# Transposing by 32x32 squares with longer runs in memory, new work orders, and one transfer queue: a transformer layer on one core

## The chip, the core and the metric

The kernel runs on one core of one Trainium2 chip. The core has five instruction streams: TensorE (PE, with its weight loads PEld), VectorE (DVE), ScalarE (ACT), GpSimd (POOL) and SyncE (SP), and 16 DMA engines that move data between its on-chip memory (SBUF, 128 partitions) and device memory. TensorE writes into PSUM, in banks of 512 float32 per partition. The metric is the device time of one execution in microseconds, the median of the runs.

## The reference

For 16 rows (batch entries) of 1024 tokens of 256 values, in float32:

```python
xn = layernorm(x)                                  # per token, over 256 values
q, k, v = xn @ Wq, xn @ Wk, xn @ Wv                # Wq, Wk, Wv: 256x256
weights = softmax(causal(q @ k.T / 16))            # 1024x1024 per row
attn = weights @ v
p = sigmoid(xn @ expert_sel.T)                     # 16 experts, the best 4 are kept and normalised
ffn = sum over the chosen experts of (relu(xn @ keys[e]) @ values[e]) * gate[e]
out = x + attn + ffn
```

## The kernel before

All matmuls are float32 in three terms: every operand is split into a rounded part (`_hi`) and the rest (`_lo`), and hi*hi, hi*lo and lo*hi are summed in PSUM. ScalarE rounds (`copy` into `*_hi`), VectorE, and for half of the expert units GpSimd, subtracts (`*_lo`).

The work of one row is cut into pieces with two-letter names. The order of all pieces is written out by hand, as strings: `FRONT` and `FIRST` for row 0, `ROW` for every later row, and in the last row `ROW` with a tail of six pieces. A `+` after a name means the next row's piece and a `-` the row's before; `WORK` is the flattened list. Every engine walks the same list and does its part of each piece it has a part in, so the list is the queue of each engine, in order, and an engine that waits in one piece holds up its later ones.

The pieces that matter here:

- `S i` scores of 128 queries against their keys (TensorE; then VectorE masks the diagonal and takes the maximum), `E i` exponential (ScalarE, L603), `I i` reciprocal, `Z i` scaling (ScalarE), `TP i` transposition inside 32x32 squares (VectorE, L810), `PW i` four DMAs of 32 partitions each out to a scratch in device memory (SP, L468), `PR i` one DMA back (SP, L473), which brings each square to its place in the full transpose, `PH i` rounding (ScalarE, into `pt_hi`), `PL i` the rest (VectorE, `pt_lo`, L815), `A i` probabilities times values (TensorE, L1039 to L1041). i runs from 0 to 7, and the width is (i+1)*128.
- `TV h`, `TW h`, `TR h`, `TH h`, `TL h` are the same route for the normalised input of the next row, in two halves; `M`, `N` its statistics and normalisation; `F`, `FH`, `FL` sums of input halves and their split (`ts_hi`, `ts_lo`); `XL` the load of a row's input (1 MB).
- `P g n` seven products for each of four groups of experts (TensorE, L1082 to L1084); between them `K` (seed), `W` and `O` (ScalarE keeps a sum, tile `kept`) and `Y`, `J` (VectorE adds). `P g 3` waits for `O g`. `U` relu and gate, `H` and `L` its split, `D` the down product (TensorE, L1103 to L1107).
- `V`, `Q` values and queries of the next row, `C` choice of experts, `G` and `GW` the gates out to a scratch (SP waits until they have landed), `GS u` two DMAs that spread a unit's gates over the partitions (SP).
- `R k` adds the residual, `RS k` stores a quarter of the output, `XR k` loads the next residual.

`XL`, `RS` and `XR` are issued by ScalarE (`load_row`, `store`, `next_residual`) in its own queue; all other transfers by SP. A `pt_hi` buffer is one deep: `PH i` also waits for `A` of the piece before. In the scratch (`square_dram`) the before kernel's runs are one square line long (32 floats, 128 bytes) on the way out and 512 bytes on the way back:

```python
to = square_dram[slot, 0:tiles * BANDS, :, a].rearrange("g i k -> i g k")
sp.dma_start(to, of[band].rearrange("i (g k) -> i g k", k=SQUARE))
```

Of the kernel before, what the change touches and what calls it, by code (L numbers as in the profile page):

```python
# [51 lines left out]
L5 D4 GS8 U6 P14 TR+0 J1 Z4 TP4 N+2 D5 H6 P21 TV+1 K2 PH3 PW4 L6 S5 TW+1 PL3 TH+0 TL+0 P26 PR4 D6 W2 E5 I5 Z5 U7 GS9
H7 L7 P22 U8 TP5 A3 H8 PH4 GS10 S6 P25 TR+1 PW5 P27 PL4 L8 O2 E6 PR5 D7 TH+1 Y2 P23 GS11 U9 U10 H9 TL+1 GS12 D8 V+3
V+1 I6 H10 L9 GS13 P24 F+ V+7 J2 Z6 V+4 TP6 A4 V+6 U11 L10 V+2 V+5 V+0 D9 P31 K3 C+0 D10 P36 H11 PH5 P32 C+1 L11 C+2
C+3 U12 S7 W3 H12 P35 P37 PW6 FH+2 FH+1 L12 O3 D11 PL5 Y3 D12 P34 GS14 FL+2 FL+1 FH+3 P33 E7 FL+3 FH+4 FL+4 U13 PR6
G+ I7 U14 GS15 H13 L13 Q+1 XL++ A5 H14 PH6 J3 Z7 GW+ U15 D13 GS+0 GS+1 H15 GS+2 L14 TP7 PL6 Q+0 L15 PW7 D14 R2 D15
# [1108 lines left out]
```

## Time and profile before

| | |
|---|---|
| median of 3 runs | 1383.16 us (1382.39 to 1385.94) |
| the profiled execution | 1383.56 us |
| its span in the profile | 1381.5 us |
| TensorE busy | 1311.9 us, 95% |
| VectorE busy | 1156.4 us, 84% |
| ScalarE busy | 696.9 us, 50% |
| mean busy share of the DMA engines, by the queues | 58.2% SP's, 11.8% ScalarE's |

The span runs from the first to the last instruction; 2.06 us of the profiled execution lie around it. Busy time of TensorE is modelled at the ends of its pipelined matmuls. Rows of the profile name an instruction by its line, engine, operation, destination and sources; the bracket at the end of a row is the engine's idle time ahead of it and what ended that.

### The profile page before, as it was taken

To read this page: it belongs to the slowest core of one execution; us is meant where nothing else is said; L and a number is where in the kernel's file an instruction comes from. 1 tells how busy PE (TensorE), PEld (TensorE's weight loads), DVE (VectorE), ACT (ScalarE), POOL (GpSimd) and SP (SyncE) were. 2 spreads that over 40 slices of the span, in tenths; PEclk is the share of its full clock that TensorE was granted. 3 is DMA by queue.
4 is the path that set the end of the run, shared out by engine and by line. 5 is a ranking of instruction groups with operands and counts; after the bars stand their busy time and mean duration, and the time that the engine had idled before them with its cause. 6 is when DMAs were issued, how large, how long until landed. Compare 5 with 4: busy or idle time off the path is not lost.

```text
span 1381.5 us, 24577 instructions
## 1 busy us (share of the span) xinstructions
PE 1311.9 (95%) x8491; PEld 1201.7 (87%) x8491; DVE 1156.4 (84%) x2564; ACT 696.9 (50%) x1394; POOL 232.9 (17%) x179
## 2 busy tenths in 40 slices
...
DMA packets 632316, 230.13 MB, mean 167 GB/s; under 512 B 441473, under 2 KB 599169, under 8 KB 632193
## 3 DMA queue, kind: packets, MB, share of 16 engines
q1 hardware_dynamic: 582864, 180.33, 58.2%
q10 hardware_dynamic: 49328, 48.24, 11.8%
...
## 4 chain that ended last, share of the span: by engine, by line
PE 54%; DMA 18%; DVE 13%; SPq 7%; ACT 4%; issue 3%; ACTq 0%; POOL 0%; DVEq 0%
DMA prob<-square_scratch 10%; SPq L468 6%; PE ps L959 5%; PE ps L960 5%; PE ps L961 5%; PE ps_acc L1103 5%; PE ps_acc L1105 5%; PE ps_acc L1107 5%; DMA square_scratch<-prob 5%; PE ps L1082 5%; PE ps L1083 5%; PE ps L1084 5%; PE ps_acc L1039 3%; PE ps_acc L1041 3%; PE ps_acc L1040 3%; DVE ts_lo L778 3%
## 5 line engine op out<-in xcount | busy, mean ns | idle before, releaser
L551 POOL TENSOR_TENSOR h_lo<-hid,h_hi 128x512 fp32r<-128x512 f32 x128 | 177.3, 1385 | 991.4 <-ACT h_hi L565 991.4
L1103 PE MATMUL ps_acc<-dn_hi,h_hi 128*128 128x256 f32 x1024 | 289.5, 283 | 1.8 <-POOL h_lo L551 1.1
L1107 PE MATMUL ps_acc<-dn_hi,h_lo 128*128 128x256 f32 x1024 | 289.7, 283 | 0.0
L1105 PE MATMUL ps_acc<-dn_lo,h_hi 128*128 128x256 f32 x1024 | 289.6, 283 | 0.0
L1103 PEld LDWEIGHTS ps_acc<-dn_hi,h_hi 128*128 128x128 f32 x1024 | 195.3, 191 | 9.6 <-POOL h_lo L551 1.5
L1105 PEld LDWEIGHTS ps_acc<-dn_lo,h_hi 128*128 128x128 f32 x1024 | 195.6, 191 | 6.5
L1107 PEld LDWEIGHTS ps_acc<-dn_hi,h_lo 128*128 128x128 f32 x1024 | 195.7, 191 | 0.0
L565 ACT ACTIVATE h_hi<-hid 128x512 fp32r<-128x512 f32 x256 | 159.9, 625 | 57.4 <-DVE hid L835 57.4
L1039 PE MATMUL ps_acc<-v_hi,pt_hi 128*128 128x256 f32 x576 | 167.3, 290 | 18.4 <-DVE pt_lo L815 18.4
L603 ACT ACTIVATE prob<-ps,neg_max 128x128 f32<-128x128 f32 (+7 forms) x128 | 94.9, 742 | 172.9 <-DVE pt_lo L815 93.8
L1041 PE MATMUL ps_acc<-v_hi,pt_lo 128*128 128x256 f32 x576 | 166.1, 288 | 0.0
L1040 PE MATMUL ps_acc<-v_lo,pt_hi 128*128 128x256 f32 x576 | 166.0, 288 | 0.0
L815 DVE TENSOR_TENSOR pt_lo<-prob,pt_hi 128x128 fp32r<-128x128 f32 (+7 forms) x128 | 96.5, 754 | 65.4 <-ACT pt_hi L565 65.3
L565 ACT ACTIVATE pt_hi<-prob 128x128 fp32r<-128x128 f32 (+7 forms) x128 | 87.3, 682 | 119.1 <-DMA prob<-square_scratch 99.9
L1039 PEld LDWEIGHTS ps_acc<-v_hi,pt_hi 128*128 128x128 f32 x576 | 113.3, 197 | 25.4 <-DVE pt_lo L815 22.3
L959 PE MATMUL ps<-xt_hi,q_hi 128*128 128x512 f32 (+4 forms) x384 | 132.0, 344 | 0.7 <-DVE plus_space L821 0.4
L960 PE MATMUL ps<-xt_lo,q_hi 128*128 128x512 f32 (+4 forms) x384 | 131.9, 343 | 0.0
L961 PE MATMUL ps<-xt_hi,q_lo 128*128 128x512 f32 (+4 forms) x384 | 131.5, 342 | 0.0
L835 DVE SCALAR_TENSOR_TENSOR hid<-ps,gates 128x512 f32<-128x512 f32 x128 | 88.0, 687 | 38.1 <-PE ps L1084 29.0
L610 ACT ACTIVATE prob<-prob,row_inv 128x128 f32<-128x128 f32 (+7 forms) x128 | 99.0, 773 | 37.1 <-DVE row_inv L856 37.1
L1040 PEld LDWEIGHTS ps_acc<-v_lo,pt_hi 128*128 128x128 f32 x576 | 113.4, 197 | 2.8
L1041 PEld LDWEIGHTS ps_acc<-v_hi,pt_lo 128*128 128x128 f32 x576 | 113.4, 197 | 0.0
...
## 6 DMA issues: line engine op xcount, KB each, us to landing
gates<-gate_scratch SPq DMA_DIRECT2D x512, 128.0 KB, 3.7
out<-xres ACTq DMA_DIRECT2D x64, 256.0 KB, 3.8
xp<-in_x ACTq DMA_DIRECT2D x15, 1024.0 KB, 8.7
square_scratch<-xp SPq DMA_DIRECT2D x120, 128.0 KB, 3.3
...
xres<-in_x ACTq DMA_DIRECT2D x60, 256.0 KB, 3.0
square_scratch<-prob SPq DMA_DIRECT2D x64, 128.0 KB, 5.0
...
```

Of the source, the lines that this page charges most:

```text
L551: nc.gpsimd.tensor_tensor(h_lo[:, 1], hid[:, 1], h_hi[:, 1].bitcast(F32), ALU.subtract).then_inc(h_low_odd, 1)
L565: return nc.scalar.activation(to, of, ACT.Copy)
L610: nc.scalar.activation(part, part, ACT.Copy, scale=row_inv[:, i:i + 1]).then_inc(prob_scaled, 1)
L959: nc.tensor.matmul(out_ap, s_hi, m_hi, start=(m == 0), stop=False)
L960: nc.tensor.matmul(out_ap, s_hi, m_lo, start=False, stop=False)
L961: ins = nc.tensor.matmul(out_ap, s_lo, m_hi, start=False, stop=(m == n - 1))
L1039: nc.tensor.matmul(to, hi, v_h, start=opens and kt == 0, stop=False, skip_group_check=True)
L1040: nc.tensor.matmul(to, hi, v_l, start=False, stop=False, skip_group_check=True)
L1041: ins = nc.tensor.matmul(to, lo, v_h, start=False, stop=closes and kt == i, skip_group_check=True)
L1103: nc.tensor.matmul(to, hi, dn_hi[:, hc], start=opens and t == 0, stop=False, skip_group_check=True)
L1105: nc.tensor.matmul(to, hi, dn_lo[:, hc], start=False, stop=False, skip_group_check=True)
L1107: ins = nc.tensor.matmul(to, lo, dn_hi[:, hc], start=False, stop=closes, skip_group_check=True)
```

## The change

The squares move in longer runs. The exponential writes its result with the four 32-wide columns of a tile apart (all tiles' first columns, then all second ones, and so on), so that after the transposition inside squares a partition's line of one column over all tiles is one run in memory, (i+1)*128 bytes on the way out and a whole partition on the way back. The readers of the transposed data (`PH`, `PL`, `TH`, `TL`, `F`, `FH`, `FL`, the statistics and the normalisation) read and write through views with runs of 32 (or 64) elements; `TH` and the subtraction of `TL` are two instructions of 512 in place of one of 1024. To fit, later rows are loaded from a second copy of the input, arranged beforehand in that order (`xs`). Where scores take two PSUM banks they now lie without a gap, and maximum and exponential read them as one run. `XL`, `RS` and `XR` go from ScalarE to SP, at their places in the list. All orders are new, and the last row has one of its own, `LAST`. The new `FIRST` is left out below.

```diff
-T1 T0 N2 N3 X0 X1 XS V3 V2 T2 T3 V0 V1 F B0 V4 B1 V6 V5 V7 C0 C1 C2 C3 B2 B3 Q1 Q0 B4 B5 FH2 B6 B7 Q2 Q3 FH1 B8 G
-FH3
+T0 T1 N3 N2 X0 X1 XS V1 V3 T3 T2 V2 V0 F B0 B1 V7 V6 B2 V5 V4 C0 C1 B3 C2 FH2 C3 B4 B5 Q3 B6 B7 Q1 Q0 G B8 FL2
 """
...
 ROW = """
-M+04 S0 M+48 P01 PR-7 K0 E0 I0 Q3 P06 W0 Z0 PH-7 TP0 P02 S1 PW0 P05 U0 PL-7 S2 O0 P07 P03 U1 E1 H0 I1 GS4 L0 PR0 Y0
-A-7 D0 Z1 P04 TP1 H1 N+0 L1 PH0 U2 R-3 J0 PL0 N+1 E2 GS5 TV+0 PW1 I2 Q2 P11 GS6 H2 L2 U3 Z2 TP2 D1 S3 K1 A0 PR1 P16
-H3 N+2 PH1 PL1 D2 P12 W1 U4 P15 E3 O1 N+3 H4 TW+0 TV+1 L3 D3 A1 P13 I3 PW2 Z3 L4 TR+0 U5 GS7 TP3 P17 Y1 H5 S4 TH+0
-L5 D4 PR2 PH2 P14 U6 TW+1 J1 D5 P21 H6 PL2 E4 L6 U7 PW3 A2 I4 K2 TR+1 GS8 PR3 TL+0 GS9 Z4 TP4 S5 H7 TH+1 PH3 D6 P22
-L7 U8 P26 D7 W2 GS10 PL3 PW4 E5 RS-3 P27 GS11 TL+1 I5 P25 H8 O2 F+ V+1 GS12 V+0 L8 A3 Y2 PR4 P23 U9 Z5 V+4 TP5 V+3
-P24 U10 H9 V+7 D8 GS13 L9 J2 PH4 H10 PL4 L10 XR3 V+5 V+2 V+6 D9 C+0 P31 C+1 C+2 U11 S6 K3 XR2 P36 FH+2 W3 PW5 H11
-D10 L11 P32 P35 A4 E6 GS14 U12 C+3 H12 P37 O3 PR5 I6 Z6 XR0 XR1 L12 Y3 D11 P33 TP6 U13 G+ P34 FL+2 GS15 PH5 FH+1
-FH+3 FH+4 FL+1 H13 PW6 GW+ PR6 PL5 D12 FL+3 FL+4 XL++ S7 L13 E7 J3 U14 A5 GS+0 I7 GS+1 U15 H14 Z7 L14 TP7 D13 H15
-GS+2 Q+1 PW7 L15 PH6 D14 R2 PL6 GS+3 Q+0 D15 R0 R1 RS2 A6 RS1 RS0
+M+04 P01 S0 K0 P06 W0 E0 P02 U0 PR-7 H0 S1 P05 I0 O0 N+0 Z0 TP0 L0 Q3 P03 P07 Y0 U1 D0 PH-7 H1 XR1 PL-7 E1 U2 L1 S2
+H2 P04 I1 A-7 Z1 J0 P11 L2 GS4 TP1 PW0 GS5 R-3 N+1 U3 PR0 GS6 S3 PH0 D1 K1 P16 H3 L3 PL0 E2 TV+0 D2 I2 P12 PW1 M+48
+W1 GS7 P15 O1 PR1 U4 Z2 RS-3 H4 D3 TW+0 TP2 P13 GS8 A0 U5 PH1 L4 H5 P17 PL1 E3 Y1 N+2 I3 Q2 U6 D4 PW2 P14 L5 A1 GS9
+TR+0 D5 J1 P21 PR2 N+3 Z3 H6 L6 K2 GS10 TP3 U7 H7 TV+1 S4 PH2 L7 P26 PW3 W2 TW+1 PL2 D6 P22 U8 TH+0 P25 D7 O2 H8
+TL+0 E4 L8 I4 P27 XR0 Z4 Y2 P23 PR3 U9 TP4 V+2 H9 A2 PH3 U10 P24 L9 GS11 TR+1 D8 PL3 H10 TH+1 J2 L10 U11 S5 GS12 V+3
+D9 E5 TL+1 I5 H11 P31 L11 D10 K3 F+ V+1 V+7 GS13 Z5 XR3 P36 P32 U12 FH+2 TP5 V+5 H12 FL+2 V+6 V+4 L12 PW4 V+0 A3 W3
+P35 XR2 FH+1 PR4 C+0 PH4 PW5 C+1 PL4 S6 O3 P37 A4 FL+1 Y3 E6 GS14 I6 FH+3 D11 PR5 Z6 P33 C+2 PH5 P34 TP6 FH+4 FL+3
+PL5 FL+4 U13 S7 H13 XL++ C+3 A5 D12 E7 L13 GS15 I7 Z7 U14 J3 PW6 D13 PR6 G+ H14 GW+ U15 GS+0 H15 GS+1 L14 PH6 TP7
+PL6 Q+0 Q+1 PW7 D14 GS+2 L15 D15 R2 R0 R1 RS2 RS1 A6 GS+3 RS0
+"""
+LAST = """
+P01 PR-7 S0 S1 K0 P02 E0 P06 U0 H0 I0 Z0 TP0 W0 L0 PW0 Q3 Q2 GS4 PH-7 P05 PL-7 D0 S2 O0 PR0 E1 P07 I1 Y0 Z1 TP1 P03
+U1 H1 A-7 U2 PH0 R-3 L1 PL0 H2 P04 PW1 J0 GS5 L2 E2 I2 S3 P11 Z2 K1 A0 D1 P16 TP2 U3 H3 PR1 W1 PW2 D2 PH1 L3 GS6 PL1
+P12 E3 P15 D3 A1 GS7 U4 I3 O1 H4 P13 PR2 Z3 P17 L4 TP3 RS-3 U5 Y1 S4 D4 P14 H5 PH2 PL2 XR1 L5 GS8 J1 D5 E4 P21 XR2
+U6 A2 I4 PW3 U7 Z4 K2 H6 PR3 TP4 L6 S5 H7 PH3 PL3 P26 GS9 W2 D6 E5 P22 U8 I5 Z5 L7 H8 TP5 P25 O2 A3 L8 PW4 S6 GS10
+D7 PR4 P27 PW5 PH4 GS11 PL4 P23 Y2 U9 E6 I6 A4 P24 U10 Z6 H9 TP6 L9 J2 S7 D8 P31 PR5 XR3 PH5 PL5 H10 L10 D9 GS12 K3
+U11 E7 I7 P36 W3 H11 Z7 D10 L11 P32 GS13 TP7 GS14 P35 D11 U12 O3 PW6 H12 P33 L12 P37 U13 Y3 A5 H13 L13 PR6 U14 PH6
+PL6 GS15 D12 P34 H14 PW7 J3 L14 PR7 XR0 D13 A6 U15 H15 D14 L15 PH7 PL7 R2 D15 R0 A7 RS0 R1 R3 RS2 RS1 RS3
 """
...
-    return pieces(ROW, r) if r + 1 < NB else pieces(ROW + "PR7 PH7 PL7 A7 R3 RS3", r)
+    return pieces(ROW if r + 1 < NB else LAST, r)
...
-            pair, part = {1: (2, 0), 2: (0, 0), 3: (2, 1), 4: (0, 1)}[n]
-            return xp[:, 2 * pair:2 * pair + 4, part * P:(part + 1) * P]
+            h, part = {1: (1, 0), 2: (0, 0), 3: (1, 1), 4: (0, 1)}[n]
+            if r == 0:
+                return xp[:, HALF * h:HALF * h + HALF, part * P:(part + 1) * P].rearrange("p t (a k) -> p t a k", a=BANDS)
+            return xp_half(h).rearrange("p (a t c k) -> p c t a k", a=BANDS, t=HALF, c=DC)[:, part]
...
+        def tile_of(r, t):
+
+            if r == 0:
+                return xp[:, t]
+            return xp_half(t // HALF).rearrange("p (b t m) -> p t b m", b=BANDS, t=HALF)[:, t % HALF]
+
+
+        def turned_half(h, c):
+
+            return xp_half(h).rearrange("p (a t c k) -> p c t a k", a=BANDS, t=HALF, c=DC)[:, c]
+
+
+        def half_of(xt, r, h, c):
+
+            return xt[:, r % 2, c, h * TOK:(h + 1) * TOK].rearrange("p (t a k) -> p t a k", t=HALF, a=BANDS)
...
+        def prob_turned(i):
+
+            return prob[:, i % 2, 0:(i + 1) * P].rearrange("p (a g k) -> p g a k", a=BANDS, k=SQUARE)
+
+
+        def keys_of(pt, i):
+
+            return pt[:, 0:i + 1].rearrange("p g (a k) -> p g a k", a=BANDS)
...
-        square_dram = nc.dram_tensor("square_scratch", (4, S // SQUARE, SQUARE, BANDS, SQUARE), F32,
+        square_dram = nc.dram_tensor("square_scratch", (4, P * S), F32,
...
         def scores_of(r, i):
...
-            return ps[:, first:first + banks, 0:n]
+            flat = ps[:, first:first + banks].rearrange("p b n -> p (b n)")
+            start = (banks - 1) * (512 - n)
+            return flat[:, start:start + n * banks]
...
+            def store(r, k):
+
+                wait_apart(sp, x_updates, UPDATE_NUMBER["R", r, k], passed)
+                sp.dma_start(one_row(out_rows, r)[:, 2 * k:2 * k + 2],
+                             xres[:, 2 * k:2 * k + 2]).then_inc(stored[k], 16)
+
+            def next_residual(r, k):
+
+                wait_apart(sp, stored[k], 16 * r, passed)
+                load_residual(r, k)
...
+                there = square_dram[slot, 0:P * P * tiles].rearrange("(b i a m) -> a i b m", b=BANDS, i=SQUARE, a=BANDS)
                 for a in range(BANDS):
                     band = slice(a * SQUARE, (a + 1) * SQUARE)
-                    to = square_dram[slot, 0:tiles * BANDS, :, a].rearrange("g i k -> i g k")
-                    sp.dma_start(to, of[band].rearrange("i (g k) -> i g k", k=SQUARE)).then_inc(into, 16)
+                    sp.dma_start(there[a], of[band].rearrange("i (b m) -> i b m", b=BANDS)).then_inc(into, 16)
...
-                of = square_dram[slot, 0:tiles * BANDS].rearrange("(g b) i a k -> (b i) g (a k)", b=BANDS)
-                sp.dma_start(to.rearrange("p (g s) -> p g s", s=P), of).then_inc(into, 16)
+                sp.dma_start(to, square_dram[slot, 0:P * P * tiles].rearrange("(p m) -> p m", p=P)).then_inc(into, 16)
...
+                if kind == "XL":
+                    sp.wait_ge(sum_lo, 4 * step[1])
+                    sp.dma_start(xp[:].rearrange("p (h t) d -> p h (t d)", h=2),
+                                 xs[bass.ds(step[1], 1)].rearrange("n h p b t c k -> p (n h) (b t c k)")
+                                 ).then_inc(xp_in, 16)
+                elif kind == "XR":
+                    next_residual(*step[1:])
+                elif kind == "RS":
+                    store(*step[1:])
...
-                copy(halves_of(xt_hi, r, h), turned_half(h)).then_inc(xt_high, 1)
+                for c in range(DC):
+                    ins = copy(half_of(xt_hi, r, h, c), turned_half(h, c))
+                ins.then_inc(xt_high, 1)
...
-                copy(pt_hi[:, 0:i + 1].rearrange("p a b -> p (a b)"), prob[:, i % 2, 0:(i + 1) * P]).then_inc(p_high, 1)
+                copy(keys_of(pt_hi, i), prob_turned(i)).then_inc(p_high, 1)
...
-                nc.scalar.activation(prob[:, i % 2, 0:n * banks].rearrange("p (a b) -> p a b", a=banks),
-                                     scores_of(r, i), ACT.Exp, bias=neg_max[:, i:i + 1],
+                squares = lambda a, order: a.rearrange(f"p ({order} k) -> p g b k", b=BANDS, k=SQUARE)
+                nc.scalar.activation(squares(prob[:, i % 2, 0:n * banks], "b g"), squares(scores_of(r, i), "g b"), ACT.Exp,
...
-            def store(r, k):
-
-                wait_apart(act, x_updates, UPDATE_NUMBER["R", r, k], passed)
-                act.dma_start(one_row(out_rows, r)[:, 2 * k:2 * k + 2],
-                             xres[:, 2 * k:2 * k + 2]).then_inc(stored[k], 16)
-
-            def next_residual(r, k):
-
-                wait_apart(act, stored[k], 16 * r, passed)
-                pair = slice(2 * k, 2 * k + 2)
-                act.dma_start(xres[:, pair], one_row(rows, r)[:, pair]).then_inc(xres_in[k], 16)
-
-            def load_row(r):
-                act.wait_ge(sum_lo, 4 * r)
-                act.dma_start(xp[:], one_row(rows, r)).then_inc(xp_in, 16)
...
-                elif kind == "XL":
-                    load_row(step[1])
-                elif kind == "XR":
-                    next_residual(*step[1:])
-                elif kind == "RS":
-                    store(*step[1:])
...
-                    nc.vector.bn_stats(stats[:, t], xp[:, t]).then_inc(stats_done, 1)
+                    nc.vector.bn_stats(stats[:, t], tile_of(r, t)).then_inc(stats_done, 1)
...
-                nc.vector.tensor_tensor(halves_of(xt_lo, r, h), x_t, halves_of(xt_hi, r, h).bitcast(F32),
-                                        ALU.subtract).then_inc(xt_split, 1)
+                for c in range(DC):
+                    ins = nc.vector.tensor_tensor(half_of(xt_lo, r, h, c), turned_half(h, c),
+                                                  half_of(xt_hi, r, h, c).bitcast(F32), ALU.subtract)
+                ins.then_inc(xt_split, 1)
                 dve.wait_ge(xt_split, n)
-                nc.vector.tensor_tensor(x_t[:, 1], x_t[:, 1], x_t[:, 0], ALU.subtract).then_inc(xt_low, 1)
+                parts = xp_half(h).rearrange("p (m c k) -> p m c k", c=DC, k=SQUARE)
+                nc.vector.tensor_tensor(parts[:, :, 1], parts[:, :, 1], parts[:, :, 0], ALU.subtract).then_inc(xt_low, 1)
...
-                nc.vector.tensor_tensor(flat(pt_lo), prob[:, i % 2, 0:(i + 1) * P], flat(pt_hi).bitcast(F32),
+                nc.vector.tensor_tensor(keys_of(pt_lo, i), prob_turned(i), keys_of(pt_hi, i).bitcast(F32),
...
-                    ins = three(ps[:, BANKS["S", r, i][0] + b, 0:max(n, 256)],
+                    start = 512 - n if banks == 2 and b == 0 else 0
+                    ins = three(ps[:, BANKS["S", r, i][0] + b, start:start + max(n, 256)],
...
+        "xs": laid("L0_attn_x").reshape(NB, 2, HALF, P, DC, BANDS, SQUARE).transpose(0, 1, 3, 5, 2, 4, 6),
```

## Rows read from the trace of the kernel before

**Rows 1.** The page: each engine's busy time in us, share of the span, instructions.
```profile
PE 1311.9 (95%) x8491; PEld 1201.7 (87%) x8491; DVE 1156.4 (84%) x2564; ACT 696.9 (50%) x1394; POOL 232.9 (17%) x179
```

**Rows 2.** Windows: one row's stretch; length, busy PE, PEld, DVE, ACT, POOL, then clock.
```profile
446.00:528.00 82.00, 80.45 (x529) 73.63 (x528) 71.68 (x161) 43.06 (x86) 12.96 (x11) 1.00 0.75 174
```

**Rows 3.** TensorE's waits from 110 to 1340 us: total, times, longest.
```profile
PE ps L1082 <- ACT kept L565: 21.9, 16, 2.8
PE ps_acc L1039 <- DVE pt_lo L815: 5.8, 4, 2.0
PE ps L959 <- ACT prob L603: 2.9, 9, 0.4
```

**Rows 4.** Timeline of ScalarE at the begin of a row: start, duration, instruction, idle before.
```profile
882.35 1.06 ACT L565 ACTIVATE pt_hi<-prob 128x1024 fp32r<-128x1024 f32 x1 [2.83 <-DMA prob<-square_scratch]
883.31 0.58 ACT L565 ACTIVATE kept<-ps 128x512 f32<-128x512 f32 x1
```

**Rows 5.** Timeline of SP's transfer issues, 850 to 884 us.
```profile
858.38 2.18 SPq L468 DMA_DIRECT2D square_scratch<-prob  x4
...
862.71 0.38 SPq L473 DMA_DIRECT2D prob<-square_scratch  x1
...
869.37 4.12 SPq L468 DMA_DIRECT2D square_scratch<-prob  x4
...
877.88 0.38 SPq L473 DMA_DIRECT2D prob<-square_scratch  x1
```

**Rows 6.** The chain that ended last, 1353 to 1382 us: start, duration, piece.
```profile
1354.05 0.31 DVE ps L862
...
1361.42 4.85 DMA square_scratch<-prob
1366.29 3.88 DMA prob<-square_scratch
...
1371.28 1.24 DVE pt_lo L815
```

**Rows 7.** Timeline of TensorE: the first matmul of the last `A 7`.
```profile
1372.56 0.58 PE L1039 MATMUL ps_acc<-v_hi,pt_hi 128*128 128x256 f32 x1 [7.91 <-DVE pt_lo L815]
```

**Rows 8.** Windows: two stretches in which the granted clock was 0.50.
```profile
302.80:306.20 3.40, 3.40 (x14) 3.12 (x15) 3.18 (x7) 2.11 (x5) 0.09 (x1) 0.50 0.09 25
...
1367.80:1378.00 10.20, 5.44 (x24) 5.20 (x24) 1.23 (x1) 1.06 (x1) 0.00 (x0) 0.50 0.16 45
```

**Rows 9.** The chain that ended last, 690 to 709 us.
```profile
693.57 3.44 DMA gate_scratch<-plus_space
...
697.10 8.14 DMA prob<-square_scratch
```

**Rows 10.** Timeline of VectorE: three instructions of one `S 6` to `PL 6`.
```profile
851.43 0.29 DVE L862 TENSOR_TENSOR ps<-ps,mask 128x128 f32<-128x128 f32 x1
...
857.25 1.10 DVE L810 STREAM_TRANSPOSE prob<-prob 128x896 f32<-128x896 f32 x1
...
870.44 1.07 DVE L815 TENSOR_TENSOR pt_lo<-prob,pt_hi 128x896 fp32r<-128x896 f32 x1
```

**Rows 11.** TensorE's waits from 0 to 110 us.
```profile
PE ps_acc L1039 <- DVE pt_lo L815: 4.8, 1, 4.8
```

**Rows 12.** Source line 892, runs of 16 elements: least, median, most ns.
```profile
L892 DVE TENSOR_TENSOR plus_space<-sel_prob,logit_space x16: 292/485/490, 33.7 to 1269.4; 128x128 f32<-128x128 f32 x16
```

**Rows 13.** Groups by line and shape, VectorE: count, busy us, mean ns, idle before.
```profile
L815 DVE TENSOR_TENSOR pt_lo<-prob,pt_hi 128x128 fp32r<-128x128 f32 x16 | 4.4, 278 | 5.1 <-ACT pt_hi L565 5.1
```

**Rows 14.** Transfers: queue, count, size, median us from issue to landing.
```profile
out<-xres ACTq DMA_DIRECT2D x64, 256.0 KB, 3.8
xp<-in_x ACTq DMA_DIRECT2D x15, 1024.0 KB, 8.7
xres<-in_x ACTq DMA_DIRECT2D x60, 256.0 KB, 3.0
square_scratch<-prob SPq DMA_DIRECT2D x64, 128.0 KB, 5.0
```

More of the change, by code:

```diff
@@ L52 @@
[L52 to L56, printed above, removed]
@@ L57 @@
-A6 GS+3 R0 R1 RS2 RS0 RS1
+Q2 FH1 FH3 FL1 FH4 FL3 FL4 S0 S1 XL+ E0 I0 P01 P02 Z0 P06 W0 TP0 E1 U0 S2 I1 P05 H0 O0 P07 L0 Y0 Z1 TP1 P03 PW0 U1
+U2 H1 S3 PR0 P04 PW1 PH0 L1 J0 M+04 D0 P11 H2 U3 PL0 K1 GS4 PR1 L2 D1 P16 D2 E2 H3 N+1 I2 N+0 Z2 GS5 P12 L3 A0 TP2
+W1 TV+0 U4 PH1 PL1 GS6 E3 P15 P17 D3 M+48 PW2 TW+0 H4 L4 A1 I3 O1 Z3 Y1 P13 U5 TP3 S4 U6 GS7 PR2 H5 PH2 PL2 L5 D4
+GS8 PW3 GS9 H6 P14 D5 J1 L6 P21 K2 U7 GS10 D6 P26 E4 P22 H7 N+3 TR+0 N+2 W2 I4 Z4 TV+1 L7 U8 A2 PR3 P25 PH3 H8 TW+1
+TP4 TH+0 PL3 O2 L8 S5 PW4 E5 TL+0 I5 D7 P27 TR+1 P23 U9 PR4 Z5 Y2 H9 TP5 U10 A3 PH4 TH+1 L9 S6 P24 D8 J2 GS11 PL4
@@ L58 @@
+U11 D9 P31 H10 H11 GS12 K3 L10 D10 PW5 L11 GS13 P36 E6 TL+1 I6 GS14 W3 F+ V+3 V+0 P32 P35 U12 FH+2 FL+2 Z6 V+2 TP6
+V+1 D11 H12 O3 FH+1 L12 P37 FL+1 V+7 Y3 V+6 FH+3 P33 U13 FL+3 V+5 V+4 C+0 P34 A4 C+1 H13 U14 PR5 C+2 D12 L13 GS15
+FH+4 PH5 PL5 FL+4 J3 XL++ H14 S7 L14 PW6 D13 C+3 A5 D14 E7 U15 PR6 G+ GW+ I7 PH6 H15 L15 PL6 R2 Z7 TP7 GS+0 Q+1 Q+0
+RS2 D15 PW7 A6 R0 GS+1 GS+2 R1 RS0 GS+3 RS1
 """
 ROW = """
-M+04 S0 M+48 P01 PR-7 K0 E0 I0 Q3 P06 W0 Z0 PH-7 TP0 P02 S1 PW0 P05 U0 PL-7 S2 O0 P07 P03 U1 E1 H0 I1 GS4 L0 PR0 Y0
@@ L207, in key_split, with build @@
     return (ext, 1) if ext <= 512 else (ext // 2, 2)
-def build(nc, x, wqt, wkt, wvs, keys, values, route, ident_dram, mask_dram, out):
+def build(nc, x, xs, wqt, wkt, wvs, keys, values, route, ident_dram, mask_dram, out):
     ctx = ExitStack()
@@ L500, in _ @@
                 kind = step[0]
-                if kind == "GW":
+                if kind == "XL":
[7 more added lines that the diff above has]
+                    store(*step[1:])
+                elif kind == "GW":
                     write_gates(step[1])
@@ L602, in exponential @@
                     act.wait_ge(p_low, NT * r + i - 1)
-                nc.scalar.activation(prob[:, i % 2, 0:n * banks].rearrange("p (a b) -> p a b", a=banks),
-                                     scores_of(r, i), ACT.Exp, bias=neg_max[:, i:i + 1],
+                squares = lambda a, order: a.rearrange(f"p ({order} k) -> p g b k", b=BANDS, k=SQUARE)
+                nc.scalar.activation(squares(prob[:, i % 2, 0:n * banks], "b g"), squares(scores_of(r, i), "g b"), ACT.Exp,
+                                     bias=neg_max[:, i:i + 1],
                                      accum_out=row_sum[:, i:i + 1]).then_inc(exp_done, 1)
```

20 lines of the change are left out of this document (6 added, 14 removed).

## The prediction, before the changed kernel was run

> **What bounds the kernel now.** I read the page first: TensorE is busy 95% of the span, VectorE 84%, ScalarE 50% [rows 1]. So the kernel is a long line of matmuls, and a change gains only where TensorE stands still or runs at the lower of its two clocks. The windows by row come second: a steady row lasts 82 to 86 us and holds about 80.4 us of matmuls, with VectorE busy 71.7 us, close behind [rows 2]. Third, TensorE's list of waits says where the rest goes: between 110 and 1340 us it is 21.9 us in 16 waits for the tile `kept`, 5.8 us in four waits of `A 6` for `pt_lo`, 2.9 us in nine short waits of `V` for a PSUM bank [rows 3]. Ahead of 110 us one wait of `A 0` is 4.8 us [rows 11]; the largest single one is the 7.91 us ahead of the last `A 7` [rows 7]. After a wait of this size the granted clock falls to 0.50, which is 1.2 GHz, for some us: 3.4 us in the row that is shown, of which half is lost [rows 8]; there are four such stretches between 110 and 1340 us, three after a wait for `kept` and one after `A 6`. In sum some 31 + 4 x 1.7 = 37 us in the middle, about 13 at the end, and a start that the change leaves mostly as it is.
>
> Fourth, the timelines say why. `kept` is late because of the queue of ScalarE: at the begin of a row `PH 7` of the row before stands ahead of `O 0`, ScalarE waits 2.83 us for the squares to come back, rounds for 1.06, and only then keeps the sum that `P 0 3` needs [rows 4]. The squares are late because SP's four issues of `PW 7` took 4.12 us, from 869.37, and `PR 7` went out at 877.88, to be read by ScalarE at 882.35 [rows 5, 4].
>
> **The last row.** Before, the list puts only 8.9 us of matmuls between `S 7` and the last `A 7` (columns moved, at the 80.45 us that a row's 173,696 columns take [rows 2]). The chain from the mask at 1354.05 to the end of `pt_lo` at 1372.5 takes 18.5 us [rows 6]. In `LAST` there are 21.0 us of matmuls between the two, more than the chain even with the old transfers, and none of the next row's work beside it. That removes 7.91 us, and the half clock of the 24 matmuls behind it: 5.44 us at 0.50, so 2.7 at full rate [rows 7, 8]. 10.6 us are to be had; late next are other `A` of that row, for which the list leaves 15 to 25 us against a chain under 18.5. I take 10, bounds 4 and 12. The 3.5 us behind the last matmul (residual, store) stay.
>
> **`O 0` goes ahead of `PH 7`.** In the new `ROW` ScalarE keeps the sum before it waits for the returning squares, and `Q 3` lies between `P 0 5` and `P 0 3` as cover. So 21.9 us of waits and three half clocks, 5, can go. What is late next is `A 7` itself: it stands 10.3 us into the row where `P 0 3` stood at 7.5, and needs a subtraction of 1.24 us [rows 6] in place of `O 0`'s 0.58 [rows 4], which is 2.1 us more room. The long runs give more: the four issues fall from 4.12 to the 2.18 that they take when nothing holds them up [rows 5], and the landing from 5.0 us [rows 14] (4.85 in the chain [rows 6]) towards the 3.8 and 3.0 of transfers in 1 KB packets [rows 14]. Against this SP now issues three stores there, at 0.38 each [rows 5]. Room gained: about 2.1 + 1.9 + 1.5 - 1.1 = 4.4 us against a mean wait of 21.9 / 16 = 1.4. I give back 7 of 27 for waits that move to `A 7`: 20, bounds 0 and 27.
>
> **`A 6` gets less room.** The list left 22.5 us of matmuls between `S 6` and `A 6`; the new one leaves 18.9. Before, a chain that made it in time ran from the mask at 851.43 over the end of the transposition at 858.35 to the end of `pt_lo` at 871.51: 20.1 us [rows 10]. Where it did not, `PR 6` stood behind `GW`, which waits 3.44 us for the gates to land, and came back in 8.14 us beside the `XL` load [rows 9]. The new list puts `PR 6` ahead of `GW`, and most of `C 3` behind the transposition, which I put at 5.5 us for 6.9. But `XL`, `GS 15` and `PW 6` follow one another on SP, and `XL` waits for `FL 4`, three VectorE instructions behind the transposition, each under the 1.10 us of the 896-wide one [rows 10], 2.4 in all. Then one issue of 0.4, two of 0.5, four in 2.2 [rows 5], a landing of 2.2 [rows 5] to 3.8, an issue of 0.4, a landing of 3.0 to 3.9 [rows 14, 6], rounding and subtraction, 2.0 [rows 4, 10]: 19.1 to 21.6 us, so 0.2 to 2.7 late. I take 1.0 in each of 14 rows, near the lower end because every wait at `A 6` also gives the row's later pieces time: 14 for the 5.8 + 1.7 of now, a loss of 6.5. Bounds: a gain of 7.5, and the rival below.
>
> **The rest.** The short waits of `V` lose half: 2, bounds 0 and 3. In row 0 `A 0` stands 15.1 us of matmuls behind `S 0` for 10.1, so most of its 4.8 us goes [rows 11], but the gates are ready no earlier and the one queue puts `XL` ahead of `PW 0`: 3, bounds -4 and 8. ScalarE loses 139 issues of 0.4 us, 56 us; at 50% busy [rows 1] that is off the path but for the waits named. VectorE gains 30 instructions' fixed cost, under 0.28 us each by the 128-wide row [rows 13], 0.5 us in a row of 82 where it is busy 71.7 [rows 2]: nothing, covered by its slack; without that cover 8 us in all. The runs of 32 elements I cost at nothing: a subtraction of 128 elements with runs of 16 took 292 ns at the least and 485 in the median [rows 12], one in a single run 278 [rows 13], so the same layout can run at the full pace. The dearer case is a rival below.
>
 The 292 ns agree, the 485 do not; by that rule the term is 0 and the sum as below, by the median it is the second rival's.
>
> **The sum** is made against the profiled execution's own 1383.56 us (span 1381.5 and 2.06 around it), 0.4 above the median of the three runs: 1383.5 - 10 - 20 + 6.5 - 2 - 3 = 1355.
>
> **The rivals.** First, the one on the other side: `XL` in SP's one queue. The 1 MB load, 8.7 us in its own queue [rows 14], goes out 3.3 us ahead of the last of `PW 6`, which then lands 5.4 us after its issue in place of 2.2 to 3.8; `A 6` is 4 us late in each of 14 rows and the clock falls after each, 1.7: 14 x 5.7 - 7.5 = +72, and with the other terms 1420. It decides from 3 us a row, waits and clock together. For it: the load beside the returning squares cost 4 us before [rows 9, 6]. Against: there it was only shared, and it ends before `PR 6` is issued. The Trainium skill's page "DMA: Bandwidth & Descriptors" (section "Queues, rings and completion order") says that a DMA engine takes turns between queues packet by packet and serves one queue in order; by that rule the load stands wholly ahead, which is this rival's time, 1420. That rival has a chance of 0.11.
>
> Second, the short runs cost VectorE what the median of 485 ns has over 278: 207 ns in 8 runs, 26 ns a run [rows 12, 13]. A row has some 420 runs of 32 or 64 in the changed views, 11 us on top of 71.7 [rows 2]. VectorE would be the bound; with a third of the 10.3 us that it waits today, a row takes 86 us for 82, and 1383.5 - 10 - 3 + 14 x 4 = 1427. For it: the 485 ns. Against: they come with a layout that also ran in 292. Chance 0.04.
>
> Third, the waits for `kept` only move to `A 7`, as the returning squares are no earlier: 1383.5 - 10 - 2 - 3 = 1369. For it: `A 7` stands only 2.8 us of matmuls behind the old `P 0 3`. Chance 0.15. Fourth, everything that waits in the middle goes, `A 6` too: 1383.5 - 12 - 27 - 7.5 - 3 - 8 = 1326. Chance 0.08.
>
> **How the numbers follow.** The forecast has 0.62, its own range 1336 to 1374. The range for 8 in 10 leaves out the first two rivals and the fourth, up to its edge, and takes in the third: 1334 to 1385. About 0.3%, 4 us, is what a measurement of this kernel can tell from no change. Faster: 0.59 of the forecast, 0.14 of the third, 0.08 of the fourth, 0.81. Same: 0.04, from the edges of the forecast and of the third. Slower: the first two rivals, 0.15.
>
> **What would show it.** The wait of the last `A 7` gone, and its 24 matmuls at full clock; `L1082 <- ACT kept` near zero; waits of `A 7` and `A 6` for `pt_lo` in their place, 14 us or less; in SP's timeline four square issues in 2.2 us; `pt_lo` at 1.2 us for 1024. I am wrong if `A 6` waits 3 us in most rows (SP's `XL` ahead of `PW 6`), if `pt_lo` takes 2 us, or if `kept` is still late.

## The result, and the profile after

The changed kernel takes 1402.96 us (median of 4 runs, 1396.4 to 1412.79) beside 1384.55 us of the kernel before (4 runs, 1382.39 to 1391.35): a ratio of 1.0163, interval 1.0116 to 1.0211. It is slower, by 1.2 to 2.1%. The forecast was 1355, its range 1334 to 1385. The profiled execution took 1412.79 us, the longest of the four; its span is 1410.8.

The page of the changed kernel: the engines' busy time, the packets, and SP's queue, which is now the only large one.

```profile
PE 1324.7 (94%) x8491; PEld 1218.0 (86%) x8491; DVE 1163.2 (82%) x2594; ACT 702.2 (50%) x1424; POOL 236.9 (17%) x179
...
DMA packets 199677, 230.15 MB, mean 163 GB/s; under 512 B 48256, under 2 KB 148608, under 8 KB 199552
...
q1 hardware_dynamic: 199552, 228.57, 53.8%
```

The same bytes move in a third of the packets, and their share of the DMA engines falls from 58.2 and 11.8% to 53.8. VectorE does 7 us more [rows 1]. So the transfers got cheaper and the time went up. TensorE's waits from 110 to 1340 us (total, times, longest) say where:

```profile
PE ps_acc L1071 <- DVE pt_lo L846: 49.0, 26, 3.2
PE ps_acc L1135 <- POOL h_lo L599: 5.9, 1, 5.9
PE ps_acc L1135 <- DVE h_lo L872: 0.9, 1, 0.9
```

The 21.9 us for `kept` are gone, and 49.0 us for `pt_lo` stand there [rows 3]. Told apart by the matmul at which they fall, in rows 1 to 14: `A 6` waits 13 times, 25.0 us, and `A 7` 13 times, 28.2 us (in the kernel before `A 6` 4 times, 6.4 us, and `A 7` never; this counts from matmul to matmul and comes out a little above the list). Windows of one whole row, of one stretch behind a late `A 7`, and of the last row's end (length, busy PE, PEld, DVE, ACT, POOL, granted clock, DMA share, GB/s):

```profile
990.50:1075.60 85.10, 80.93 (x530) 74.10 (x529) 72.19 (x163) 43.37 (x88) 13.44 (x10) 1.00 0.57 168
1088.50:1091.00 2.50, 2.50 (x13) 2.50 (x13) 2.46 (x6) 1.14 (x2) 0.34 (x1) 0.50 0.15 43
1384.00:1400.00 16.00, 16.00 (x116) 14.98 (x116) 10.26 (x15) 8.56 (x13) 3.09 (x3) 1.00 0.44 136
```

A row has lengthened to 85.10 us. The granted clock falls to 0.50, 1.2 GHz, after a wait of 2.25 us at the `A 7` of 1087.75; in rows 1 to 14 there are 11 such stretches, 47.8 us in all, for 4 and 13.7 us before, and half of that time is lost. Eight of them, 37.5 us, lie at a late `A 7`, three, 10.2 us, at a late `A 6`; one more, 6.8 us, lies at the end of row 0. At the end of the last row TensorE is busy without a gap, at full clock, where it had waited 7.91 us [rows 7, 8].

The miss by stretches, from the first matmul of each row's `S 0`: the start and row 0 end at 134.8 us for 127.0, rows 1 to 14 take 1197.8 us for 1163.7, the last row and the tail 78.2 for 90.8. Against the sum, that is +10.8, +49.6 and -2.6 us.

Why `A 6` is late is read in SP's issues and VectorE's and TensorE's work of one row, 1040 to 1090 us. SP first:

```profile
1057.45 0.40 SPq L542 DMA_DIRECT2D xp<-in_xs  x1
1057.90 1.12 SPq L463 DMA_DIRECT2D gates<-gate_scratch  x2
1059.06 2.30 SPq L508 DMA_DIRECT2D square_scratch<-prob  x4
1066.86 0.34 SPq L512 DMA_DIRECT2D prob<-square_scratch  x1
1067.24 0.43 SPq L473 DMA_DIRECT2D gate_scratch<-plus_space  x1
1070.47 2.37 SPq L463 DMA_DIRECT2D gates<-gate_scratch  x4
1072.89 2.17 SPq L508 DMA_DIRECT2D square_scratch<-prob  x4
...
1079.26 0.52 SPq L512 DMA_DIRECT2D prob<-square_scratch  x1
```

VectorE (the mask of `S 6`, `TP 6`, the last of `FL`, `TP 7`, and `PL 6`):

```profile
1050.19 0.30 DVE L893 TENSOR_TENSOR ps<-ps,mask 128x128 f32<-128x128 f32 x1
...
1054.27 1.11 DVE L842 STREAM_TRANSPOSE prob<-prob 128x896 f32<-128x896 f32 x1
...
1056.74 0.69 DVE L807 TENSOR_TENSOR ts_lo<-xp,ts_hi 128x512 fp32r<-128x512 f32 x1
...
1066.84 1.24 DVE L842 STREAM_TRANSPOSE prob<-prob 128x1024 f32<-128x1024 f32 x1
...
1071.17 1.09 DVE L846 TENSOR_TENSOR pt_lo<-prob,pt_hi 128x896 fp32r<-128x896 f32 x1 [3.09 <-ACT pt_hi L613]
```

TensorE (the first matmuls of `A 6` and of `A 7`):

```profile
1072.32 0.39 PE L1071 MATMUL ps_acc<-v_hi,pt_hi 128*128 128x256 f32 x1 [2.21 <-DVE pt_lo L846]
...
1087.75 0.39 PE L1071 MATMUL ps_acc<-v_hi,pt_hi 128*128 128x256 f32 x1 [2.25 <-DVE pt_lo L846]
```

`TP 6` has ended at 1055.38. SP stands at `XL` until `FL 4` has ended at 1057.43, issues it, two transfers for `GS 15`, and then `PW 6`, whose fourth issue ends at 1061.36. `PR 6`, which waits for the landing, goes out at 1066.86: 5.5 us later. From the mask to the end of `pt_lo` the chain takes 22.1 us, and the list leaves 18.9. This row has the longest chain of rows 1 to 13, which all have a load and a wait at `A 6`: the median is 20.2 us, with 3.5 from the fourth issue to `PR 6`. `TP 7`, ended at 1068.08, waits too: SP stands behind `GW` for the gates to land, issues four transfers of gates, and `PW 7` goes out 4.8 us late; `PR 7` follows at 1079.26, behind more gates and three stores.

Row 14 has the same order and no load, as there is no row 16 to load. There `TP 6` ends at 1316.06, and SP's issues of `PW 6` and `PR 6` are:

```profile
1316.09 1.77 SPq L508 DMA_DIRECT2D square_scratch<-prob  x4
1319.44 0.34 SPq L512 DMA_DIRECT2D prob<-square_scratch  x1
```

The chain takes 16.9 us, and `A 6` does not wait.

The transfers (queue, count, size, median us from issue to landing):

```profile
xp<-in_xs SPq DMA_DIRECT2D x15, 1024.0 KB, 5.2
...
square_scratch<-prob SPq DMA_DIRECT2D x64, 112.0 KB, 4.2
```

The load lands in 5.2 us where it took 8.7 in ScalarE's queue, at another place in the list [rows 14], and `PW 6`, the 112 KB behind it, takes 4.2 for 2.4 before.

### The profile page after: what moved, and what is told of

Its sections match the earlier page's. It is cut to its first block, busy times and chain, and to the rows that moved or that the text cites. A ratio compares the mean times of both kernels' runs of the same rounds, so it can differ in the third digit from the quotient of the medians.

```text
span 1410.8 us, 24636 instructions
## 1 busy us (share of the span) xinstructions
PE 1324.7 (94%) x8491; PEld 1218.0 (86%) x8491; DVE 1163.2 (82%) x2594; ACT 702.2 (50%) x1424; POOL 236.9 (17%) x179
## 3 DMA queue, kind: packets, MB, share of 16 engines
q1 hardware_dynamic: 199552, 228.57, 53.8%
## 4 chain that ended last, share of the span: by engine, by line
PE 56%; DMA 15%; SPq 13%; DVE 9%; issue 4%; ACT 3%; POOL 0%; DVEq 0%; ACTq 0%
DMA prob<-square_scratch 6%; SPq L463 6%; PE ps_acc L1135 6%; PE ps_acc L1137 6%; PE ps_acc L1139 6%; PE ps L990 5%; PE ps L992 5%; PE ps L991 5%; DMA square_scratch<-prob 5%; PE ps L1114 5%; PE ps L1115 5%; PE ps L1116 5%; SPq L508 4%; DMA gate_scratch<-plus_space 3%; PE ps_acc L1071 3%
## 5 line engine op out<-in xcount | busy, mean ns | idle before, releaser
L599 POOL TENSOR_TENSOR h_lo<-hid,h_hi 128x512 fp32r<-128x512 f32 x128 | 181.3, 1417 | 999.8 <-ACT h_hi L613 999.8
L1071 PE MATMUL ps_acc<-v_hi,pt_hi 128*128 128x256 f32 x576 | 174.7, 303 | 49.0 <-DVE pt_lo L846 49.0
L1072 PE MATMUL ps_acc<-v_lo,pt_hi 128*128 128x256 f32 x576 | 171.5, 298 | 0.0
L1071 PEld LDWEIGHTS ps_acc<-v_hi,pt_hi 128*128 128x128 f32 x576 | 119.1, 207 | 60.5 <-DVE pt_lo L846 57.6
L1073 PE MATMUL ps_acc<-v_hi,pt_lo 128*128 128x256 f32 x576 | 171.3, 297 | 0.0
L1072 PEld LDWEIGHTS ps_acc<-v_lo,pt_hi 128*128 128x128 f32 x576 | 119.3, 207 | 2.8
L866 DVE SCALAR_TENSOR_TENSOR hid<-hid,gates 128x512 f32<-128x512 f32 x128 | 115.7, 904 | 4.9 <-DMA gates<-gate_scratch 4.4
L1073 PEld LDWEIGHTS ps_acc<-v_hi,pt_lo 128*128 128x128 f32 x576 | 119.0, 207 | 0.0
```

The costliest lines, as they stand in the source:

```text
L599: nc.gpsimd.tensor_tensor(h_lo[:, 1], hid[:, 1], h_hi[:, 1].bitcast(F32), ALU.subtract).then_inc(h_low_odd, 1)
L866: nc.vector.scalar_tensor_tensor(out=hid[:, u % 2], in0=(chain, sums, hid[:, 0], hid[:, 1])[n], scalar=0.0, in1=gates[:, n], op0=ALU.max, ...
L1071: nc.tensor.matmul(to, hi, v_h, start=opens and kt == 0, stop=False, skip_group_check=True)
L1072: nc.tensor.matmul(to, hi, v_l, start=False, stop=False, skip_group_check=True)
L1073: ins = nc.tensor.matmul(to, lo, v_h, start=False, stop=closes and kt == i, skip_group_check=True)
```

## The experiments

The kernel before ran beside them, with medians of 1386.52, 1383.7 and 1384.79 us in the three groups; ratios are against it. Theory A: the one queue, with `XL` ahead of `PW 6`. Theory B: the new orders leave too little room, whoever issues. Theory C: the longer runs land later.

**The one queue taken back.**

```diff
-                if kind == "XL":
-                    sp.wait_ge(sum_lo, 4 * step[1])
-                    sp.dma_start(xp[:].rearrange("p (h t) d -> p h (t d)", h=2),
...
+                elif kind == "XL":
+                    load_row(step[1])
+                elif kind == "XR":
+                    act_residual(*step[1:])
+                elif kind == "RS":
+                    act_store(*step[1:])
```

> The changed kernel, with XL, RS and XR issued by ScalarE again, at their places in the list; orders, LAST and long runs stay. Theory A (the one queue: XL stands ahead of PW 6 in SP's queue, waits there for FL 4, and its 1 MB lands ahead of the squares): the 49.0 us that TensorE waits for pt_lo fall below 20 and the time to 1360 to 1372. Theory B (the new orders leave A 6 and A 7 too little room, whoever issues): pt_lo stays at 40 to 50 us and the time at 1395 to 1405. Theory C (the longer runs land later: 512 KB back in 5.9 us, 4.4 before): the time stays at 1395 to 1405 and the landing at 5.9.

Measured: 1344.98 us, ratio 0.9705 (0.9672 to 0.9737), better than theory A asked. Its waits from 110 to 1300 us:

```profile
PE ps_acc L1092 <- DVE pt_lo L867: 10.3, 11, 2.2
PE ps L1135 <- ACT ps L610: 3.7, 6, 1.3
PE ps L1135 <- ACT kept L610: 0.3, 1, 0.3
```

`A 6` waits nowhere; all 10.3 us are `A 7`. No stretch of half clock is left in rows 1 to 14. In these orders the queue alone turned a gain of 40 us into a loss of 18.

**The orders alone.**

```diff
-    return pieces(ROW, r) if r + 1 < NB else pieces(ROW + "PR7 PH7 PL7 A7 R3 RS3", r)
+    return pieces(ROW if r + 1 < NB else LAST, r)
...
(FRONT, FIRST, ROW and LAST as in the change; layout and queues as before)
```

> The kernel before with all new orders and LAST; squares in short runs and ScalarE's queue as before. Theory A (the one queue): 1360 to 1375, as nothing stands ahead of PW 6 in SP's queue. Theory B (too little room in the new orders): 1400 to 1415, as the chain is no shorter than before. Theory C (the longer runs land later): 1365 to 1378.

Measured: 1392.77 us, ratio 1.0046 (1.0021 to 1.0071). No theory had this. Waits from 110 to 1310 us:

```profile
PE ps_acc L1047 <- DVE pt_lo L823: 31.5, 15, 3.8
PE ps L1090 <- ACT ps L573: 9.2, 11, 1.8
PE ps L1090 <- DVE v_lo L767: 2.6, 3, 1.0
PE ps L1090 <- ACT kept L573: 0.7, 2, 0.5
```

`kept` is no longer waited for, and nearly all of it has moved to `A 7` (29.1 us in 13 waits in rows 1 to 14; `A 6` has one, 0.8). With short runs the new `ROW` costs: rows 1 to 14 take 1178.6 us for 1163.7, which eats the 10 or so that `LAST` gives.

**The long runs alone.**

```diff
-    return pieces(ROW if r + 1 < NB else LAST, r)
+    return pieces(ROW, r) if r + 1 < NB else pieces(ROW + "PR7 PH7 PL7 A7 R3 RS3", r)
...
(the changed kernel with FRONT, FIRST and ROW of the kernel before; XL, RS, XR on ScalarE)
```

> The long runs alone: the kernel before's FRONT, FIRST and ROW, the last row as before, XL, RS and XR issued by ScalarE. Theory A: 1372 to 1382, as the four issues of PW 7 get shorter and less is waited for kept. Theory B: the same. Theory C (the longer runs land later): 1388 to 1400, with 512 KB back in 5.5 us or more.

Measured: 1335.29 us, ratio 0.9622 (0.959 to 0.9655): 51 us where theories A and B gave it 4 to 14, and theory C falls (512 KB are back in 4.5 us). This is the whole layout, with the views of its readers and the gapless scores; these were not tried apart. A window over 14 rows and more:

```profile
110.00:1290.00 1180.00, 1179.33 (x7818) 1094.99 (x7816) 1056.72 (x2345) 638.18 (x1292) 195.22 (x147) 1.00 0.61 177
```

TensorE stands still for 0.67 us of 1180, at full clock; a row takes 79.8 us. SP's timeline at the place of [rows 5] shows why:

```profile
840.39 2.26 SPq L509 DMA_DIRECT2D square_scratch<-prob  x4
842.69 1.62 SPq L464 DMA_DIRECT2D gates<-gate_scratch  x2
845.32 0.34 SPq L513 DMA_DIRECT2D prob<-square_scratch  x1
```

The four issues of `PW 7` take 2.26 us for 4.12, the gates behind them 1.62 for 3.16, and `PR 7` goes out 4.93 us after the first issue, where it went out 8.51 us after it. That is 3.6 us more for `A 7` and for ScalarE's `PH 7`, against a mean wait for `kept` of 1.4.

**The one queue alone.**

```diff
+                if kind == "XL":
+                    sp.wait_ge(sum_lo, 4 * step[1])
+                    sp.dma_start(xp[:], one_row(rows, step[1])).then_inc(xp_in, 16)
...
-                elif kind == "XL":
-                    load_row(step[1])
```

> The one queue alone: the kernel before with XL, RS and XR issued by SP, at their places in its own orders, where XL stands behind PW 6 and PR 6. Theory A: A 6 is spared, and the stores and XL delay PW 7: 1385 to 1395. Theories B and C: 1380 to 1386, no change.

Measured: 1392.41 us, ratio 1.0029 (1.001 to 1.0049): the size of theory A's loss, at the edge of what can be told. Waits from 110 to 1310 us:

```profile
PE ps L1078 <- ACT kept L583: 35.6, 17, 4.3
```

The stores now stand ahead of `PR 7`, and `kept` is waited for 13.7 us longer. That the stores are the cause is not shown: `PR 7` goes out 8.6 us behind `TP 7`, for 9.0 before (means of rows 2 to 13), and its squares have landed at 13.8 us for 13.5. `A 6` waits nowhere: in this order `XL` stands behind `PR 6`.

**Long runs and the one queue, in the old orders.**

```diff
(the changed kernel with FRONT, FIRST, ROW and the last row of the kernel before)
```

> Long runs and the one queue, with all orders of the kernel before (the last row too). There XL stands behind PW 6 and PR 6. Theory A (the place of XL ahead of PW 6 is what costs): 1335 to 1348. Theory A2 (one queue costs with long runs wherever XL stands, as the stores, loads and squares land one behind the other): 1375 or more.

Measured: 1335.54 us, ratio 0.9641 (0.9593 to 0.969), the same as with ScalarE's queue. So in the old orders one queue costs nothing once the runs are long; theory A2 falls.

**The orders and the one queue, with short runs.**

```diff
(the one queue alone, with FRONT, FIRST, ROW and LAST of the change)
```

> The new orders, LAST and the one queue, but the short runs of the kernel before. If orders and queue cost what they cost one by one with short runs (6 each): 1392 to 1402. If XL ahead of PW 6 costs here what it costs with long runs (58): 1440 to 1455.

Measured: 1457.1 us, ratio 1.0518 (1.0493 to 1.0543). That is 2 us above the second range expected. One by one the two cost 6 us each; together 72. Its waits from 110 to 1385 us, SP's issues of one `XL`, `GS 15` and `PW 6`, and the landing of `PW 6`:

```profile
PE ps_acc L1043 <- DVE pt_lo L819: 70.6, 27, 5.8
...
1094.70 0.40 SPq L522 DMA_DIRECT2D xp<-in_x  x1
1095.14 1.23 SPq L442 DMA_DIRECT2D gates<-gate_scratch  x2
1096.41 6.50 SPq L487 DMA_DIRECT2D square_scratch<-prob  x4
...
square_scratch<-prob SPq DMA_DIRECT2D x64, 112.0 KB, 5.5
```

`A 6` waits 54.8 us in 13 waits. Behind the load the four issues take 6.50 us here and 5.3 in the median of rows 1 to 13, for 2.18 [rows 5]. The long runs are not what hurts: with them `A 6` waits half as long.

**`XL` behind `PR 6`, still in the one queue.**

```diff
-PL5 FL+4 U13 S7 H13 XL++ C+3 A5 D12 E7 L13 GS15 I7 Z7 U14 J3 PW6 D13 PR6 G+ H14 GW+ U15
+PL5 FL+4 U13 S7 H13 C+3 A5 D12 E7 L13 GS15 I7 Z7 U14 J3 PW6 D13 PR6 XL++ G+ H14 GW+ U15
```

> The changed kernel with one edit: in ROW, XL moved behind PR 6, still issued by SP in the one queue. Theory A (its place ahead of PW 6): waits for pt_lo at A 6 gone, 1350 to 1370. Theory A2 (the one queue wherever XL stands): 1395 or more.

Measured: 1367.66 us, ratio 0.9876 (0.9832 to 0.992): as theory A has it. Its list for `pt_lo` (110 to 1300 us) is all `A 7`:

```profile
PE ps_acc L1071 <- DVE pt_lo L846: 21.4, 11, 4.1
```

**`XL` alone issued by ScalarE.**

```diff
(of the first experiment's edit only the part for XL; RS and XR stay with SP)
```

> The changed kernel with XL alone issued by ScalarE; RS and XR stay in SP's one queue. Theory A (XL): 1345 to 1358. Theory A3 (the stores and the residual loads ahead of PW 7 and PR 7 cost as much as XL): 1375 to 1390, with the waits at A 7 left.

Measured: 1353.12 us, ratio 0.9774 (0.9712 to 0.9837), within theory A's range. `pt_lo` is waited for 17.4 us in 13 waits, all of `A 7`. Row 0 takes 82.2 us, for 93.2 in the changed kernel: in `FIRST` too `XL` stands ahead of `PW 6`, and SP waited 19.3 us there for `FL 4`. So of the 58 us of the queue, 50 are `XL`, in `ROW` and in `FIRST`, and some 8 the stores and residual loads; with runs from 1347.77 to 1362.57 us the 8 are rough.

**A small `XL` at its old place.**

```diff
-                    sp.dma_start(xp[:].rearrange("p (h t) d -> p h (t d)", h=2),
-                                 xs[bass.ds(step[1], 1)].rearrange("n h p b t c k -> p (n h) (b t c k)")
+                    sp.dma_start(xp[:].rearrange("p (h t) d -> p h (t d)", h=2)[:, :, 0:64],
+                                 xs[bass.ds(step[1], 1)].rearrange("n h p b t c k -> p (n h) (b t c k)")[:, :, 0:64]
```

> The changed kernel with one edit: XL loads one eighth of a row (64 of 512 elements of each half and partition, 128 KB for 1 MB), at its old place in SP's one queue; the rest of the row's input is left as it was, so later rows are computed from partly stale input. It still waits for FL 4. If the bytes ahead of the squares are what costs: 1360 to 1375, with PW 6 landing 2 to 3 us after its last issue. If SP's wait for FL 4, which holds PW 6 back, is what costs: 1390 to 1405. If both share it: between the two.

Measured: 1379.19 us, ratio 0.9965 (0.9936 to 0.9995): between the two. The load takes 64 of 1024 elements of each half and partition, so it is 64 KB, a sixteenth, and not the 128 KB expected; the kernel leaves out the rest of the later rows' input. TensorE's waits from 110 to 1300 us, SP's wait for `FL 4` in the same stretch, the load, and the landing of `PW 6`:

```profile
PE ps_acc L1071 <- DVE pt_lo L846: 29.9, 18, 3.9
...
SPq L542 <- DVE ts_lo L807: 141.4, 14, 19.3
...
xp<-in_xs SPq DMA_DIRECT2D x15, 64.0 KB, 2.0
...
square_scratch<-prob SPq DMA_DIRECT2D x64, 112.0 KB, 2.3
```

SP waits as long as in the changed kernel, and `PW 6` goes out as late, 3.7 us behind `TP 6` in the median row, and yet `A 6` waits 3.4 us for 25.0. So the wait uses up the room of `A 6`, and the bytes, 1.9 us in the landing, bring it over; the bytes without the wait were not tried. `A 7` keeps its 29.4 us (27.3 by the list, for 21.4 with the load behind `PR 6`), so the wait has a part in this too; the rest is what SP does between `PR 6` and `PR 7`.

**Two pieces of gates behind `PW 7`.** In SP's timeline of the first experiment, `GW` and four transfers of `GS 0` and `GS 1` stand ahead of `PW 7`; `TP 7` has ended at 1017.58:

```profile
1015.25 0.34 SPq L473 DMA_DIRECT2D gate_scratch<-plus_space  x1
1017.28 2.37 SPq L463 DMA_DIRECT2D gates<-gate_scratch  x4
1019.69 2.03 SPq L508 DMA_DIRECT2D square_scratch<-prob  x4
1021.76 4.43 SPq L463 DMA_DIRECT2D gates<-gate_scratch  x4
1026.23 0.58 SPq L512 DMA_DIRECT2D prob<-square_scratch  x1
```

```diff
-U15 GS+0 H15 GS+1 L14 PH6 TP7 PL6 Q+0 Q+1 PW7 D14 GS+2
+U15 H15 L14 PH6 TP7 PL6 Q+0 Q+1 PW7 GS+0 GS+1 D14 GS+2
```

> The changed kernel with XL, RS and XR issued by ScalarE (1345.0), and in ROW GS+0 and GS+1 moved behind PW 7. In SP's timeline their four transfers stand ahead of PW 7, whose transposition has ended 2 us before. If that is what is left of the waits of A 7: pt_lo falls from 10.3 us to under 4 and the time to 1333 to 1340. If the order as a whole is tight: 1342 to 1348.

Measured: 1333.59 us, ratio 0.9621 (0.9596 to 0.9646). Waits from 110 to 1300 us:

```profile
PE ps_acc L1092 <- DVE pt_lo L867: 2.8, 3, 1.2
```

Moving two pieces is worth 11 us; most of the waits that `A 7` had left were theirs.

**`LAST` behind the old `ROW`.**

```diff
(long runs, ScalarE's queue, FRONT, FIRST and ROW of the kernel before, and LAST)
```

> Long runs and LAST for the last row, the kernel before's FRONT, FIRST and ROW, and XL, RS and XR issued by ScalarE: the parts of the change that cost nothing, by the runs so far. In the long runs alone the last A 7 still waits 7.3 us, and the matmuls behind it run at half the clock. Expected if LAST does there what it does in the changed kernel: 1335.3 less 8 to 11, so 1324 to 1328. If the order of the last row only goes well behind the new ROW: 1333 to 1338.

Measured: 1324.66 us, ratio 0.956 (0.9519 to 0.96), 10.6 below the long runs alone. A steady row of it:

```profile
926.80:1006.60 79.80, 79.80 (x532) 74.15 (x531) 72.22 (x163) 43.22 (x88) 13.28 (x10) 1.00 0.62 179
```

No matmul of `A` waits in the last row, and this is the lowest median of all, 4.4% below the kernel before.

**With the new front and row 0 as well.**

```diff
(as the one above, with FRONT and FIRST of the change)
```

> Long runs, the new FRONT, FIRST and LAST, the kernel before's ROW, and XL, RS and XR issued by ScalarE. In the runs so far the new front and row 0 end 3.4 us earlier where ScalarE issues the loads, and the old ROW takes 79.8 us a row: 1324.7 less 3 to 5, so 1319 to 1323. If row 1 gives it back: 1323 to 1328.

Measured: 1325.98 us, ratio 0.9572 (0.9548 to 0.9595): no better than without them. The new row 0 ends 1.8 us earlier, 126.1 for 127.9, and row 1 takes 85.3 us for 80.9, which gives it back.

## Why the prediction was wrong, by its own steps

**What bounds the kernel** was read rightly: the time is TensorE's standing still and its half clock. A row without either takes 79.8 us; the 14 rows of the changed kernel take 80.6 us more than 14 x 79.8, and 25.0 + 28.2 of waits and half of 47.8 make 77.1.

**The last row**, 10 forecast: right. The stretch is 12.6 shorter, a little over the bound of 12, and `LAST` put behind the old `ROW` gave 10.6.

**`O 0` ahead of `PH 7`**, 20 forecast: the signs came, `kept` fell from 21.9 us to 0.4 and the four issues of `PW 7` to 2.17 us; but this is the step that failed most, in both its halves. With short runs the new orders gain nothing by it: in the orders alone the waits stand at `A 7`, 29.1 us, which is the third rival's mechanism. And the gain was sized from the wrong part: the long runs alone, with `O 0` at its old place, end the waits for `kept` and nearly all others. I had put them at 3.4 us of room; `PR 7` went out 3.6 us earlier, so that size was right, but I did not see that it alone covers a mean wait of 1.4. The room that I gave `A 7` counted 1.1 us for three stores on SP. It left out `GW`'s wait for the gates' landing and the four transfers behind it, which stand ahead of `PW 7` on the same queue, and hold it 4.8 us in the row shown. So 7 was given back where 28.2 us of waits and half of 37.5 were due, 47 in all: some 40 of the miss of 57.8. The runs take this apart. By the lists `A 7` waits 26.0 us in the changed kernel, 17.4 with the load on ScalarE, 10.3 with the stores and residual loads there too, and 2.8 with `GS 0` and `GS 1` behind `PW 7`.

**`A 6` gets less room**, a loss of 6.5 forecast: mis-sized. The chain was added up rightly, 20.2 us in the median row for 19.1 to 21.6, with a landing of 3.5 for 2.2 to 3.8; only the row shown is above, 22.1 with a landing of 5.5. What failed is the pick of 1.0 us a row, and no half clock: `A 6` waits 25.0 us, 1.9 in each of 13 rows, for 14, and half of 10.2 is lost besides. The reason for the low pick, that a wait at `A 6` gives the later pieces time, did not hold: `A 7` was late in the same 13 rows.

The first rival, with a chance of 0.11, named the right place, `XL` ahead of `PW 6`: with `XL` behind `PR 6` `A 6` waits nowhere. I had argued that the load was only shared before and ends ahead of `PR 6`; but it lies ahead of `PW 6`, and that is what counts. The rival's sizes did not come: `A 6` is late by 1.9 us and not 4, and the clock fell at 3 of its 13 waits. That its 1420 lies near the profiled execution's 1412.8 is luck, as most of that miss is at `A 7`, where it had nothing. The Trainium skill's page "DMA: Bandwidth & Descriptors" (section "Queues, rings and completion order") has the descriptors of one queue taken in order; the runs agree: the same issues with 64 KB in place of 1 MB ahead land `PW 6` in 2.3 us for 4.2.

None of my three signs of being wrong came; of the things to look for, the one that failed was the waits for `pt_lo`, 49.0 us in place of 14 or less.

**The rest.** Row 0, a gain of 3 forecast: it lost 7.8 with the front. The load again: SP waits 19.3 us for `FL 4` in row 0, at `XL`, ahead of `PW 6`. Row 1 starts at 134.8 us; with a small `XL` and the same wait at 128.1, with `XL` on ScalarE at 123.3 for the 127.0 of before, a gain of 3.7.
With the queue left to ScalarE the change takes 1345, 10 below the forecast and in its own range; but the forecast had counted the queue's costs, so that is no hit. The chance of 0.15 for all slower cases together was too low for a change that puts a waiting 1 MB load ahead of the tightest transfer of each row.
